# The end of a pipelined two-layer attention kernel by query tile, with slots, kinds of shift and banks of all items set anew

## The diff under test

The last item's FFN is cut by query tile t (128 tokens) instead of by hidden features: `pe_last_in`, `pe_last_deep` and `pe_last_out` make products of 128 columns, one tile after the other, with all four feature blocks of a tile in one bank; the Relu, cast and difference of the last item go by tile too, and the last output is added and stored by tile (`dve_last_out`, two DMAs, two banks `OUT_LAST`). In the written-out end, the copy of the turned attention moves from ScalarE to VectorE, proj of item 15 moves ahead of out of item 13, both halves of h2 of item 14 stand ahead of the last `pe_ft`, the first half of h3 ahead of `pe_last_in`, and the low part of h1 of item 14 moves from VectorE to GpSimd.

The tables `SLOTS`, `FIRST`, `SHIFT`, `SHIFT_LAG`, `SHARED`, `STARTING`, `ADIST_KIND` and `ADIST_SLOT` (engine and slot of the distance tables of item 0) have new entries. `ENDING` is as before.

```diff
-SHARED = ({"qk": 7, "v": 7, "ft": 0, "f0": 7, "proj": 7, "xn": 7},
-          {"qk": 1, "v": 0, "ft": 7, "f0": 7, "h3": 7, "h0": 0, "h1": 1,
-           "out": 0, "proj": 1, "xn": 0, "h2": 7})
-STARTING = {0: {'xn': 2, 'v': 0}, 1: {'xn': 1, 'qk': 0}}
-ADIST_KIND = 'GDGDGDGADDADDAAG'
-ADIST_SLOT = [-1, -2, -1, -2, -1, -2, 1, -1, -1, -1, -1, 5, 5, -1, 0, 5]
+SHARED = ({"qk": 1, "v": 7, "ft": 7, "f0": 7, "proj": 7, "xn": 1},
+          {"qk": 1, "v": 7, "ft": 7, "f0": 7, "h3": 7, "h0": 0, "h1": 7,
+           "out": 1, "proj": 1, "xn": 0, "h2": 7})
+STARTING = {0: {'xn': 2, 'v': 0}, 1: {'xn': 2, 'qk': 7}}
+ADIST_KIND = 'GDGDGDADADDADDGG'
+ADIST_SLOT = [-1, -2, -1, -2, -1, -2, -1, -2, -1, -1, -1, 1, -1, -1, 2, 2]
+OUT_LAST = (4, 7)
 SLOTS = {
-    "qk": (6, 2), "v": (2, 1), "xn": (14, 13), "att": (15, 14), "proj": (15, 14), "ft": (6, 3), "f0": (10, 10),
-    "h0": (11, 9), "h1": (14, 9), "h2a": (15, 15), "h2b": (0, 0), "h3a": (0, 6), "h3b": (1, 7), "out": (0, 11),
-    "qk_out": (8, 2), "v_out": (4, 1), "xn_out": (13, 15), "acc_out": (4, 4), "norm": (12, 11), "f_norm": (4, 0),
-    "ft_out": (6, 3), "f0_out": (11, 0), "h0_out": (11, 9), "h1_out": (15, 10), "h2_out": (6, 0), "h3_out": (11, 7),
-    "stats0": (0, 0), "stats1": (1, 1), "mean": (7, 6), "hi": (12, 4), "rden": (9, 10), "proj_out": (16, 15),
-    "f_stats0": (0, 0), "f_stats1": (0, 0), "f_mean": (3, 0), "out_out": (6, 12),
-    "low": (11, 7), "pool_norm": (8, 8), "bias": (12, 2), "pool_ffn": (1, 0), "f0_add": (12, 0), "low_in": (2, 7),
-    "low0": (8, 9), "low1": (15, 13), "low2": (3, 2), "low3": (4, 7),
+    "qk": (6, 2), "v": (2, 1), "xn": (14, 15), "att": (15, 14), "proj": (15, 14), "ft": (7, 3), "f0": (10, 13),
+    "h0": (8, 9), "h1": (15, 11), "h2a": (15, 15), "h2b": (0, 0), "h3a": (1, 5), "h3b": (4, 7), "out": (0, 11),
+    "qk_out": (6, 2), "v_out": (4, 1), "xn_out": (14, 14), "acc_out": (4, 4), "norm": (12, 10), "f_norm": (4, 0),
+    "ft_out": (7, 3), "f0_out": (11, 9), "h0_out": (13, 9), "h1_out": (15, 12), "h2_out": (1, 0), "h3_out": (12, 7),
+    "stats0": (6, 4), "stats1": (7, 4), "mean": (7, 8), "hi": (12, 6), "rden": (9, 10), "proj_out": (16, 15),
+    "f_stats0": (0, 0), "f_stats1": (2, 0), "f_mean": (2, 0), "out_out": (7, 12),
+    "low": (11, 7), "pool_norm": (10, 8), "bias": (12, 5), "pool_ffn": (1, 0), "f0_add": (14, 0), "low_in": (1, 5),
+    "low0": (7, 10), "low1": (15, 13), "low2": (0, 3), "low3": (6, 8),
 }
 FIRST = {
-    "qk": 9, "qk_out": 9, "hi": 14, "low": 14, "stats0": 2, "stats1": 5, "mean": 7, "norm": 10, "v": 2, "v_out": 0,
-    "xn1": 2, "xn1_out": 1, "qk1": 5, "qk1_out": 5, "hi1": 7, "low1st": 5, "stats_2": 0, "mean_2": 0, "pool_2": 0,
-    "norm_2": 3, "xn2": 7, "xn2_out": 8, "w0": 2, "w1": 5, "w2": 11, "w0_out": 4, "w1_out": 5, "w2_out": 12,
-    "wkv": 0, "brow": 6,
+    "qk": 10, "qk_out": 10, "hi": 15, "low": 14, "stats0": 1, "stats1": 1, "mean": 10, "norm": 12, "v": 3,
+    "v_out": 0, "xn1": 4, "xn1_out": 1, "qk1": 5, "qk1_out": 5, "hi1": 7, "low1st": 6, "stats_2": 0, "mean_2": 0,
+    "pool_2": 2, "norm_2": 3, "xn2": 5, "xn2_out": 7, "w0": 2, "w1": 7, "w2": 11, "w0_out": 1, "w1_out": 8,
+    "w2_out": 14, "wkv": 0, "brow": 4,
 }
-SHIFT = ("PPPG" "GGGD" "PDPP" "PGAG", "GPGD" "GGAP" "PGDA" "AGGG")
+SHIFT = ("PPGP" "DGGD" "GDPP" "PPGA", "GGGD" "GGAP" "PGDG" "AGAG")
-SHIFT_LAG = ("2121121123212311", "1321122223111112")
+SHIFT_LAG = ("3322212123212121", "1211122323112212")
...
+    def pe_last_deep(pe, t, p):
+        b = bank_of(f"h{2 + t}", LAST)
+        pe.wait_ge(last_lo if p else last_hi, t + 1)
+        if p == 0:
             bank_free(pe, b)
+        for n in range(4):
+            for k in range(4):
+                mm = pe.matmul(bank[b][:, n * P:(n + 1) * P], w_ff1[:, k, n * P:(n + 1) * P],
+                               fh_last[:, 0, p, k, t * P:(t + 1) * P], start=(p == 0 and n == 0 and k == 0),
+                               stop=(p == 1 and k == 3), skip_group_check=True)
+        if p == 1:
             mm.then_inc(last_h, 1)
...
     def pe_end(pe):
...
         pe_last_att_t(pe)
+        pe_proj(pe, c)
         pe_out(pe, a)
-        pe_proj(pe, c)
-        pe_hidden(pe, b, 2, [0])
+        pe_hidden(pe, b, 2, [0, 1])
         pe_ft(pe, c)
-        pe_hidden(pe, b, 2, [1])
+        pe_hidden(pe, b, 3, [0])
         pe_last_in(pe, 0)
         pe_last_in(pe, 1)
-        pe_hidden(pe, b, 3, [0, 1])
-        for half in range(2):
+        pe_hidden(pe, b, 3, [1])
+        for t in range(QT):
             for p in range(2):
-                for g in (2, 3):
-                    pe_last_deep(pe, g, half, p)
+                pe_last_deep(pe, t, p)
         pe_out(pe, b)
-        for half in range(2):
+        for t in range(QT):
             for p in range(2):
-                pe_last_out(pe, half, p)
+                pe_last_out(pe, t, p)
...
+    def dve_last_att_t(dve):
+        dve.wait_ge(attt_ps, 1)
+        dve.wait_ge(proj_ps, LAST)
+        dve.tensor_copy(att_t[:, :], bank[bank_of("att", LAST)][:, 0:T]).then_inc(attt_sb, 1)
+    def dve_last_out(dve, t):
+        b = LAST - B
+        dve.wait_ge(h2_ps, b + 1 + t)
+        if t == 0:
+            dve.wait_ge(out_stored[b % 2], 16 * (b // 2))
+        dve.scalar_tensor_tensor(out=outb[:, b % 2, t * D:(t + 1) * D], in0=bank[OUT_LAST[t]][:, 0:D],
+                                 scalar=s_cols[:, 2:3], in1=x_item(b)[:, t, :], op0=ALU.mult,
+                                 op1=ALU.add).then_inc(out_ready, 1)
...
     def dve_end(dve):
...
         dve_last_attention(dve, 1)
+        dve_last_att_t(dve)
         dve_residual(dve, c)
...
-        low_hidden(dve, b, 1)
...
-        dve_out(dve, c)
+        for t in range(QT):
+            dve_last_out(dve, t)
...
-        act_last_att(act)
...
+        for t in range(QT):
+            n = LAST - B
+            sp.wait_ge(out_ready, n + 1 + t)
+            sp.dma_start(out_d[:, n * QT + t, :], outb[:, n % 2, t * D:(t + 1) * D]).then_inc(out_stored[n % 2], 16)
...
         low_hidden(pool, ITEMS - 2, 0)
+        low_hidden(pool, ITEMS - 2, 1)
         pool.wait_ge(f_rstd, 3 * (ITEMS - 1) + 1)
```

More of the change, by code:

```diff
@@ L740, in pe_last_in @@
             pe.wait_ge(f_lo, B)
-        for g in range(2):
-            for j in range(2):
-                k0 = (2 * g + j) * P
-                mm = pe.matmul(bank[bank_of(f"h{g}", LAST)][:, j * T:(j + 1) * T], w_ff0[:, k0:k0 + P], fx16[:, p, :],
-                               start=(p == 0 and j == 0), stop=(p == 1), skip_group_check=True)
+        for t in range(QT):
+            for k in range(4):
+                mm = pe.matmul(bank[bank_of(f"h{t}", LAST)][:, k * P:(k + 1) * P], w_ff0[:, k * P:(k + 1) * P],
+                               fx16[:, p, t * P:(t + 1) * P], start=(p == 0 and k == 0), stop=(p == 1),
+                               skip_group_check=True)
@@ L765, in pe_last_out @@
-    def pe_last_out(pe, half, p):
-        b = bank_of("out", LAST)
-        pe.wait_ge(last_lo if p else last_hi, half + 3)
-        if half == 0 and p == 0:
-            bank_free(pe, b)
-        for t in range(QT):
-            for k in (2 * half, 2 * half + 1):
-                mm = pe.matmul(bank[b][:, t * D:(t + 1) * D], fh_last[:, 1, p, k, t * P:(t + 1) * P], w_ff2[:, k, :],
-                               start=(half == 0 and p == 0 and t == 0 and k == 0),
-                               stop=(half == 1 and p == 1 and k == 3), skip_group_check=True)
-        if half == 1 and p == 1:
+        for n in range(4):
+            for k in range(4):
+                mm = pe.matmul(bank[b][:, n * P:(n + 1) * P], w_ff1[:, k, n * P:(n + 1) * P],
+                               fh_last[:, 0, p, k, t * P:(t + 1) * P], start=(p == 0 and n == 0 and k == 0),
+                               stop=(p == 1 and k == 3), skip_group_check=True)
@@ new lines, in pe_last_deep, with pe_last_out @@
+        if p == 1:
+            mm.then_inc(last_h, 1)
+            last_reader[b] = (last_sb, t + 3)
+    def pe_last_out(pe, t, p):
+        b = OUT_LAST[t]
+        pe.wait_ge(last_lo if p else last_hi, t + 3)
+        if p == 0:
+            bank_free(pe, b)
+        for k in range(4):
+            mm = pe.matmul(bank[b][:, 0:D], fh_last[:, 1, p, k, t * P:(t + 1) * P], w_ff2[:, k, :],
+                           start=(p == 0 and k == 0), stop=(p == 1 and k == 3), skip_group_check=True)
+        if p == 1:
@@ L1503, in _ @@
                 sp_out(sp, i - 3)
-        for it in range(ITEMS - 3, ITEMS):
+        for it in range(ITEMS - 3, LAST):
             sp_out(sp, it)
+        for t in range(QT):
+            n = LAST - B
+            sp.wait_ge(out_ready, n + 1 + t)
+            sp.dma_start(out_d[:, n * QT + t, :], outb[:, n % 2, t * D:(t + 1) * D]).then_inc(out_stored[n % 2], 16)
         for p in range(2):
-            sp.wait_ge(out_stored[p], 16 * B // 2)
+            sp.wait_ge(out_stored[p], 16 * (B // 2 + p))
     @block.gpsimd
```

23 lines of the change are left out of this document (4 added, 19 removed).

## The program it belongs to

```python
x = x + L0_attn(layernorm(x))   # 16 heads of 8; softmax(q k^T / sqrt(8) - softplus(alpha_h) * |i - j|) v, out_w, out_b
x = x + L0_ffn(layernorm(x))    # tanh(x @ W @ W1 @ W2 + bias)
x = x + L1_attn(layernorm(x))   # k, v through a latent of 32; softmax((q k^T / sqrt(128)) * exp(-0.01 |i - j|)) v, W_o
x = x + L1_ffn(layernorm(x))    # weights of +1 and -1: 256 -> 512 -> relu -> 512 -> relu -> 128
```

## Baseline

| | |
|---|---|
| median of 3 runs (lowest to highest) | 354.88 us (352.27 to 354.99) |
| the profiled execution | 355.89 us, span 354.0 us |
| TensorE busy | 332.3 us, 94% |
| VectorE, ScalarE, GpSimd busy | 279.5, 272.8, 260.6 us |
| instructions | 11138 |

### One profiled run, no edit

The page is one execution under the profiler, slowest core; times in us unless marked ns, Lnnn a source line. Parts: engine busy times, 40 slices in busy tenths (PEclk is TensorE's granted clock), DMA queues, the critical chain, the costliest instruction groups (busy, mean ns, idle before and its releaser), DMA issues.

```text
span 354.0 us, 11138 instructions
## 1 busy us (share of the span) xinstructions
PE 332.3 (94%) x3526; PEld 245.2 (69%) x3526; DVE 279.5 (79%) x1349; ACT 272.8 (77%) x588; POOL 260.6 (74%) x662
## 2 busy tenths in 40 slices
PE   6599979999999999999999989999999999999886
PEld 4266657777777777776767667777777777776664
DVE  6876789888989898888897968788587786866255
ACT  4576767877777777777878889898888889888832
POOL 6468767777777767777888898988888796868210
PEclk9879999999999999999999999999999999999989
DMA  5202642323233222324232324122241322011000
GB/s 140 67 1 66 163 131 77 108 74 113 72 115 119 67 89 95 100 88 119 80 106 73 116 70 113 34 85 84 80 120 33 107 62 79 3 49 34 0 17 30
DMA packets 42374, 28.14 MB, mean 79 GB/s; under 512 B 9095, under 2 KB 38478, under 8 KB 42318
## 3 DMA queue, kind: packets, MB, share of 16 engines
q1 hardware_dynamic: 41752, 27.18, 25.9%
q10 hardware_dynamic: 566, 0.26, 0.3%
HBM read 14.09 MB, written 13.09 MB: 77 GB/s over the span
## 4 chain that ended last, share of the span: by engine, by line
PE 73%; DVE 8%; ACT 5%; SPq 4%; DMA 4%; issue 4%; POOL 1%; POOLq 0%; DVEq 0%; ACTq 0%
PE bank L550 19%; PE bank L565 14%; PE bank L547 8%; PE bank L591 8%; PE bank L525 5%; PE bank L539 5%; PE bank L612 5%; PE bank L604 3%; SPq L1411 3%; DVE att_t L922 2%; PE bank L573 2%; DVE scored L857 2%; PE bank L657 2%; DMA dqk<-parts 1%; ACT probs L1078 1%
## 5 line engine op out<-in xcount | busy, mean ns | idle before, releaser
L1078 ACT ACTIVATE probs<-bank 128x512 f32<-128x512 f32 x256 | 148.4, 602 | 44.6 <-PE bank L550 39.2
L857 DVE CUSTOM_DVE_ANT_0 scored<-bank,decay 128x256 f32<-128x256 f32 x256 | 93.1, 415 | 25.0 <-PE bank L525 24.7
L1324 POOL TENSOR_SCALAR scored<-scored,negbias 128x256 f32<-128x256 f32 x224 | 105.9, 486 | 4.8
L857 DVE CUSTOM_DVE_ANT_0 scored<-bank,adist 128x256 f32<-128x256 f32 x256 | 92.6, 415 | 18.3 <-PE bank L525 15.1
L550 PE MATMUL bank<-ident,scored 128*128 128x128 f32 x704 | 103.5, 277 | 2.2 <-ACT probs L1078 1.8
L550 PEld LDWEIGHTS bank<-ident,scored 128*128 128x128 f32 x704 | 78.1, 141 | 26.0 <-issue 18.0
L565 PE MATMUL bank<-probs,vpad 128*32 128x256 f32 x1024 | 68.5, 385 | 0.0
L547 PE MATMUL bank<-ident,scored 128*128 128x128 f32 x320 | 48.5, 274 | 0.0
L1315 POOL TENSOR_SCALAR negbias<-mx 128x2 f32<-128x2 f32 x144 | 33.1, 237 | 18.0 <-DVE mx L857 17.4
L565 PEld LDWEIGHTS bank<-probs,vpad 128*32 128x32 f32 x1024 | 26.7, 109 | 25.1 <-issue 7.2
L857 DVE DVE_READ_ACCUMULATOR2_ANT mx<- 128x1 f32 x512 | 41.9, 82 | 0.0
(11 more groups left out here) (195 smaller groups left out, 447.2 us busy)
## 6 DMA issues: line engine op xcount, KB each, us to landing
dqk<-parts SPq DMA_DIRECT2D x120, 64.0 KB, 2.0
stack<-dqk SPq DMA_DIRECT2D x30, 256.0 KB, 2.9
dacc<-acc_sb SPq DMA_DIRECT2D x15, 256.0 KB, 2.2
att_rows<-dacc SPq DMA_DIRECT2D x15, 128.0 KB, 2.5
den_rows<-dden SPq DMA_DIRECT2D x15, 128.0 KB, 2.4
out_dram<-outb SPq DMA_DIRECT2D x8, 128.0 KB, 1.8
x_sb<-in_L_attn_x_dram SPq DMA_DIRECT2D x1, 640.0 KB, 4.5
den_in<-acc_sb SPq DMA_DIRECT2D x30, 8.0 KB
```

What stands on the lines that cost most here:

```text
L857: red = dve.tensor_tensor_reduce(scored[:, r, t, :], bank[c % QUAD][:, t * T:(t + 1) * T], tab[:, (1 - t) * P:(1 - t) * P + T], 1.0, NEG_B ...
L1078: act.activation(probs[:, c % RING, :, :], turn_bank(c)[:, :].rearrange("p (a c) -> p a c", a=2), ACT.Exp).then_inc(probs_ready, 1)
L1324: sh = pool.tensor_scalar(scored[:, r, t, :], scored[:, r, t, :], negbias[:, 2 * r + t:2 * r + t + 1], 1.0, ALU.add, ALU.mult)
```

## Expected

TensorE's queue was taken as the bound. Start -0.6, layer 0 0, items 8 and 9 -0.7, rest of layer 1 -1.5, end -2.8 sum to -5.6: 350.3 profiled, 349.3 us as median, range 346.0 to 353.0.

## Measured

The kernel now needs 1.5% less time.

The changed kernel takes 348.39 us (median of 4 runs, 347.09 to 351.01), the kernel before beside it 354.39 (4 runs): ratio 0.985, 95% interval 0.9805 to 0.9895. A second comparison gave 349.82 against 353.85, ratio 0.989 (0.985 to 0.9931). Forecast were 349.3 us and faster by more than 1%. Both came true in the first comparison (the second one's interval alone reaches past 0.99), but by terms that are not all the forecast's: layer 1 gave 2.9 us more (items 10 to 15), item 1 took 1.7 that I had not seen.

The account below looks back on a forecast made before the run.

Parts of the forecast that it names:

- 0.25 + 1.54: End: proj waiting for the copy alone saves 0.25 us, full clock after the closed hole 1.54, before the last item's first Relu.
- step (4): End: by query tile, the second layer's Relu of tile 0 needs half of 32 products; adds end at 348.4, 3.3 us earlier.
- The small products: Last item: halved columns double the products to 96, costing 0 to 1.1 us; taken as 0.
- rival B: End: the clock falls anyway (price 1.54 us) or small products are slow (up to 1.1); 350.8 in the worse case; chance 0.10.
- rival C: Layer 0: VectorE sets the pace if D pieces take 580 ns, losing up to 9.2 us; 358.5 us; chance 0.07.
- the P head: Layer 1: P heads, each costing TensorE two more products, go from three to two, saving 0.22 us per item.
- some contention goes: Layer 1, last items: no norm or query/key part left for GpSimd; with the 0.22, 0.3 us each for 13 to 15.
- the double A: Items 8 and 9: two successive A shifts on ScalarE keep TensorE waiting; that hole, up to 0.74 us idle, closes.
- The late head 2: Items 8 and 9: heads 1 and 2 both G in slot 3, so the second comes an estimated 0.6 us late.
- The start: Item 0: GpSimd's first negated maxima move earlier; -0.6 us (bounds -1.2 and +0.5), carried on through SP's unchanged queue.
- A: Only the end pays: GpSimd loses layer 1's saving and the start's gain ends in waits; -2.8, 352.1 us; chance 0.18.
- D: Layer 1 and end: every hole closes, about -8 us, 346.9 us; chance 0.05.

Follow-up runs that it names:

- experiments 3 and 4: On the kernel before: 3, only the end's new order and two moved pieces, 352.66 us; 4, only query tiles and two last transfers, 353.56 us.
- experiment 11: The kernel before with layer 1's FFN output products in bank 7 instead of bank 0: 353.49 us, ratio 0.9999.
- experiment 7: The changed kernel with head 1 of layer 1 a P again instead of a G: ratio 0.9901 to the kernel before.
- experiment 9: The kernel before with the low part of h1 in layer 1 in GpSimd's slot 14 instead of 13: 358.15 us, ratio 1.0128.
- experiment 8: The changed kernel with SP, in item 1, issuing the denominators' three transfers ahead of item 2's stack load: 347.53 us, ratio 0.983 to the kernel before.
- experiment 10: The changed kernel with item 0's own tables and distance tables as in the kernel before: 349.30 us, ratio 0.987 to the kernel before.
- experiment 2: The kernel before with the eight new tables alone and the end as it was: 351.16 us, ratio 0.9917.

## Afterwards

### Why the prediction was right, and where it was not

**The end: right, by its own steps, but one share misplaced.** First Relu of the last item 9.63 behind the last p x v products instead of 11.42: 1.79, the sum of 0.25 + 1.54 in the forecast. The second layer's Relu of tile 0 starts at 341.92, right behind ScalarE's four of item 14. The last adds end 3.22 earlier (forecast 3.3) and the span 2.9 (2.8). Wrong was whose work that is: step (4) gave the tiles 1.5 us and experiments 3 and 4 leave them 0.3. Half of h3's products had been moved by the order as well, and I let the tiles take credit for it. The clock's part is also less certain than I had it: with the old order and its hole, four of the five traces fall to 0.50 to 0.54, the fifth (experiment 11) stays at 1.00 and has its first Relu at 10.11. By that one trace the clock is worth 1.3 and the order ahead of the Relu 0.5, against the forecast's 1.54 and 0.25; only their sum was right.

**The small products: right.** 58 to 59 ns each over the 64, between the forecast's 55 and 66. Only 40 products are added, not half of the 96: the last item's 16 output products had 128 columns before. The Trainium skill, TensorE: Matmul & The Clock Gate, section Back-to-back issue gap, has 81 ns for that width with weight loads; the measurement decides against it here. The second half of rival B is out.

**Layer 0 and rival C: right.** D pieces take 349 ns there (forecast 361, rival C 580). Items 2 to 7 are 0.5 shorter in all rather than equal. Rival C's 580 was misread, though: it is the mean of two sorts. In layer 1 of the kernel before one D piece in four starts within 0.1 us of the low part of h2 on GpSimd and lasts 1.25 to 1.30 us; the other three last 0.34 to 0.36. Item 11, low part and two D pieces:

```profile
221.61 1.16 POOL L1339 TENSOR_TENSOR fh<-fr,fh 128x512 f16<-128x512 f32 x1
...
221.63 1.56 DVE L895 TENSOR_SCALAR scored<-scored,mx 128x256 f32<-128x256 f32 x2
```

In the changed kernel none of the 16 lasts over 0.40. Layer 0 has no low part of h, so this collision does not occur there.

**Layer 1, items 10 to 15: the term that was mis-sized.** Forecast -1.5, measured -4.4 (3.4 + 1.0). I worked out the P head (0.22, measured 0.17 in late items and -0.06 in full ones, experiment 7) and wrote "some contention goes" with a price of under 0.1 an item. That was the mis-sized term: TensorE's idle time ahead of the projection, which waits for the attention product, fell by 2.2 us over items 10 to 15, half of the 4.4. Groups of layer 1 (221 to 307 before, 219.5 to 303.5 after), first before, then after, beside the earlier trace rows:

```profile
L922 DVE TENSOR_TENSOR att_t<-att_rows,den_rows 128x256 f32<-128x256 f32 x4 | 4.4, 1108 | 0.0
...
L612 PE MATMUL bank<-w_raw,att_t 128*128 128x128 f32 x16 | 2.8, 300 | 1.5 <-DVE att_t L922 1.5
...
L612 PEld LDWEIGHTS bank<-w_raw,att_t 128*128 128x128 f32 x16 | 2.1, 190 | 2.4 <-DVE att_t L922 2.4
```

```profile
L892 DVE TENSOR_SCALAR scored<-scored,mx 128x256 f32<-128x256 f32 x16 | 5.0, 355 | 0.3
...
L613 PE MATMUL bank<-w_raw,att_t 128*128 128x128 f32 x16 | 2.8, 300 | 0.1
...
L919 DVE TENSOR_TENSOR att_t<-att_rows,den_rows 128x256 f32<-128x256 f32 x4 | 2.1, 532 | 0.0
...
L613 PEld LDWEIGHTS bank<-w_raw,att_t 128*128 128x128 f32 x16 | 2.1, 190 | 0.8 <-DVE att_t L919 0.6
```

The attention product fell from 1108 to 532 ns and the D pieces from 580 to 355, with GpSimd busier than before. How, item 12 of the changed kernel shows, GpSimd and VectorE:

```profile
257.40 0.94 POOL L1332 TENSOR_SCALAR scored<-scored,negbias 128x256 f32<-128x256 f32 x2
258.30 0.38 POOL L1323 TENSOR_SCALAR negbias<-mx 128x2 f32<-128x2 f32 x1
258.64 1.17 POOL L1347 TENSOR_TENSOR fh<-fr,fh 128x512 f16<-128x512 f32 x1
...
257.96 0.64 DVE L919 TENSOR_TENSOR att_t<-att_rows,den_rows 128x256 f32<-128x256 f32 x1
```

Shift pieces of 0.49 us now stand where the low part stood when the product starts, so it waits 0.2 instead of 0.7 (in items 13 to 15 it lasts 0.42, so it doesn't wait at all); and the low part follows directly, ahead of the later shifts, so h2's weight loads wait 0.12 at most and not as in experiment 9. The Trainium skill, SBUF — State Buffer, section Who interferes with whom, has the rule: a VectorE instruction with two inputs in SBUF and a GpSimd one that reads there exclude each other, and the first holds for its whole length. The trace agrees (1.11 against 0.42), and so does the other side: in experiment 7, where the product starts 0.12 us first, it takes 0.42 and the low part 1.33. I had used that rule for the D pieces alone, in a rival against the change, and had not looked for where it already cost. That the product's wait is a cause is shown by TensorE's idle time ahead of the projection: 0.27 us each in items 11 and 12, 0.48 in 13 and 14, 0.65 in 15 before, and 0.07, 0 and 0 after; those items gained 0.44, 0.85 and 1.0. No single edit of the kernel before gave the gain, since the only one tried moved the wait to h2. How the rest, about half, divides stays open: the P head is part of it, and a closed wait elsewhere was worth 0.05 (experiment 11).

**Items 8 and 9: wrong in sum, and partly the trace's doing.** Forecast -0.7, measured about 0. The kernel before's profiled 35.67 is the low end of 35.67 to 37.02 over seven traces, so a hole read there was not a fixed one. The wait behind the double A is gone (0.53 in item 9), but head 11 still waits 0.34 for ScalarE in item 8, and head 3 there waits 0.34 instead of 0.12. The late head 2, which I had put at 0.6, came true: in item 9 TensorE waits 0.42 to 0.52 for GpSimd's shift of it in all six traces with both G. In experiment 7 that wait is gone, and 0.93 for the attention product stands later in the same item. The changed kernel and experiment 7, item 9:

```profile
188.69 1.09 PE L551 MATMUL bank<-ident,scored 128*128 128x128 f32 x8 [0.42 <-POOL scored L1332]
```

```profile
195.97 0.71 PE L613 MATMUL bank<-w_raw,att_t 128*128 128x128 f32 x4 [0.93 <-DVE att_t L919]
```

The second kind of wait comes and goes from trace to trace (0.6 to 0.95 in four with the old tables, none in three), which hides in the item's length what head 2 costs.

**The start: its sign not shown, its carrying-on wrong.** Item 1 starts 0.4 earlier in the mean (forecast 0.6), and the two ranges overlap. The sentence "SP's queue behind them is unchanged, so the gain is carried on" failed: item 1 is 1.7 longer, with VectorE's queue behind the reciprocal. VectorE waited there before too: not at all in four of the seven traces with the old tables, 1.0 to 1.3 us in three; with the new ones (experiment 8 apart) 1.2 to 2.4 us in all six, as the transfer lands 3.3 to 4.2 us behind its issue instead of 2.7 to 2.8. Why, the runs don't tell. In experiment 8, with the other order in SP's queue, the wait is gone and item 1 lasts 18.19, 0.8 less than the shortest with the wait (19.00, experiment 10).

**The rivals.** A fell by experiment 2, C by the D pieces, the clock half of B by the rows of the end. D's total of -8 was not reached. That the forecast's total came out so closely was luck: item 1's +1.7 stood against layer 1's further -2.9 and smaller misses of both signs.

### What to carry to other kernels

When an instruction lasts twice as long in one stage as in another, look at its single durations and not at the mean, and find its neighbour on the other engine (VectorE and GpSimd here) before planning anything else. Which of the two starts first decides: with the longer one a little later, as in the changed kernel, TensorE stood idle for it 0.2 to 0.65 us less in each late item; still later, as in experiment 9, an item took 0.58 more. A saved P head was worth 0.17 at most. Put a wait for a transfer behind nothing that the bound engine needs, or issue that transfer ahead of a blocked one in its queue. And read a hole in two traces before pricing it: the full items, whose waits are for other engines, repeat to 0.03 us, items that wait for transfers don't.

### What the runs showed of the hardware that I had not expected

- An idle stretch does not always bring the lower clock. In item 1 VectorE's waits of 1.63 and 2.41 us, with TensorE idle for 1.44 and 2.22 behind them, were followed by 0.57 and 0.50; waits of 1.0 to 1.8 us in seven other traces, with TensorE idle for 1.0 to 1.8, were followed by 1.00. The end's hole of 2.2 us brought about 0.5 four times and 1.00 once. A price taken from one trace's clock is a price with a chance.
- A block of code of 16 KB fetched while SP issued the last output coincided, in both traces of the same program, with an issue of 2.2 us instead of 0.45 and a landing after 3.6 instead of 1.7.
